# Tensor-product and attention passes: one operand of the widest VectorE operations in PSUM, transposed one-hots compared from broadcast offset rows

## What was changed

In the tensor pass `hot` moves from SBUF to a PSUM bank, and the two banks of `pm` become one. In the attention pass the exponentials are written twice, to a PSUM bank (`ex`), which `weigh` reads, and to `wrow`. `hotT` is no longer a transpose: the weights stage turns the edges' target offsets into rows of int16 in DRAM (`rel_rows`), SyncE loads the row of a group broadcast to all partitions, and VectorE compares it with each partition's own number. `hot_b`, its transposes, their copy and the copy that widened `hot_b` go away, and ScalarE makes `hot` one group ahead instead of three.

```diff
+        T = sh.groups * J
+        chunks = [(at, min(P, T - at)) for at in range(0, T, P)]
+        full = T // P
+        rel = sb("rel_kept", [P, T])
+        rel_row = sb("rel_row", [P, len(chunks), P], I16)
+        pr = ctx.enter_context(nc.psum_tensor("pr", [P, 4, 512], F32))
+        rel_kept = sem("rel_kept")
+        rel_turned = sem("rel_turned")
+        rel_taken = sem("rel_taken")
...
+            sp.wait_ge(rel_taken, START + 1)
+            rows = core.rel_rows.rearrange("g (j p) -> (g j) p", p=P)
+            sp.dma_start(rows[0:full * P, :].rearrange("(c k) p -> k c p", k=P), rel_row[:, 0:full, :]).then_inc(rel_stored, DMA)
+            sp.dma_start(rows[full * P:T, :], rel_row[0:T - full * P, full, :]).then_inc(rel_stored, DMA)
             sp.wait_ge(loaded, START + n * DMA)
...
+            act.wait_ge(rel_turned, START + 1)
+            for c in range(0, len(chunks), 4):
+                n = min(4, len(chunks) - c)
+                if c + n > full:
+                    n -= 1
+                    taken = nc.scalar.copy(rel_row[0:T - full * P, full, :], pr[0:T - full * P, full // 4, full % 4 * P:full % 4 * P + P])
+                if n:
+                    taken = nc.scalar.copy(rel_row[:, c:c + n, :], pr[:, c // 4, 0:n * P].rearrange("k (c p) -> k c p", p=P))
+            taken.then_inc(rel_taken, 1)
             nc.scalar.copy(w.ident_b[:, :], core.ident[:, :])
...
+            for c, (at, k) in enumerate(chunks):
+                turned = nc.tensor.transpose(pr[0:k, c // 4, c % 4 * P:c % 4 * P + P], rel[:, at:at + k], core.ident[:, :])
+            turned.then_inc(rel_turned, 1)
             pe.wait_ge(zeroed, START + 3)
...
@@ -2280,13 +2314,14 @@
         rows = sb("rows", [P, U, J, D])
         raw = sb("raw", [tiles, P * Y])
         y = sb("y", [P, Y, tiles])
-        hot = sb("hot", [P, 2, J, RANGE])
         hoty = sb("hoty", [P, 2, J, Y, RANGE])
         hot_place = sb("hot_place", [P, 2, WIN])
         agg = sb("agg", [P, 2, Y, J, RANGE])
         msg = sb("msg", [P, 2, D])
         ps = [bank(f"ps{i}") for i in range(4)]
-        pm = [bank(f"pm{i}") for i in range(2)]
+        pm = bank("pm")
+        p_hot = bank("p_hot")
+        hot = p_hot[:, 0:2 * J * RANGE].rearrange("p (s j d) -> p s j d", s=2, d=RANGE)
         pw = bank("pw")
         py = bank("py")
         rel_loaded = sem("rel_loaded")
...
-                nc.scalar.copy(msg[:, g.s, :], pm[g.s][:, 0:D]).then_inc(msg_ready[g.s], 1)
+                nc.scalar.copy(msg[:, g.s, :], pm[:, 0:D]).then_inc(msg_ready[g.s], 1)
...
-                pe.wait_ge(msg_ready[s], START + g.n)
+                if g.near(-1):
+                    pe.wait_ge(msg_ready[1 - s], START + g.near(-1).n + 1)
                 for c in range(Y):
-                    last = nc.tensor.matmul(pm[s][:, 0:D], agg[:, s, c, :, :].rearrange("p t d -> p (t d)"), w_mix[:, c, :],
...
+        nc.vector.tensor_tensor(self.line_far[:, :], core.line[:, :], core.order[:, 1:2], ALU.subtract)
...
-        p_hotT = ctx.enter_context(nc.psum_tensor("p_hotT_l2", [P, J, P], BF16))
         p_eT = psum("p_eT", 512)
+        p_ex = psum("p_ex", 512)
+        ex = p_ex[:, 0:2 * Q].rearrange("p (s j h) -> p s j h", s=2, h=H)
...
+                    sp.wait_ge(hotT_made[u - 1], START + t + (u > 0))
+                    sp.dma_start(rel_row[:, :], core.rel_rows[ds(rnd * U + u, 1), :].broadcast_to([P, J * P])).then_inc(row_loaded[u], DMA)
 
...
+            def make_turned_hots(g):
+
+                if g is None:
+                    return
+                dve.wait_ge(row_loaded[g.u], START + g.t * DMA + DMA)
+                if g.near(-2):
+                    dve.wait_ge(scored[g.near(-2).u], START + g.near(-2).t + 1)
+                nc.vector.tensor_scalar(hotT[:, g.s, :, :], rel_row[:, :].rearrange("p (j e) -> p j e", e=P), win.mine[:, :], None,
+                                        ALU.is_equal).then_inc(hotT_made[g.u], 1)
+
...
-                    dve.wait_ge(ex_ready, START + g.near(-2).k + 1)
+                    dve.wait_ge(ex_kept, START + g.near(-2).k + 1)
...
@@ -2923,11 +2979,13 @@
                 wide = [P, J, H, HD]
                 nc.vector.tensor_tensor(wrow[:, s, :, 0:D].rearrange("p j (h c) -> p j h c", h=H),
                                         rows[:, u, :, 0:D].rearrange("p j (h c) -> p j h c", h=H),
-                                        wrow[:, s, :, D:ROW].unsqueeze(3).broadcast_to(wide), ALU.mult).then_inc(weighed[u], 1)
+                                        ex[:, s, :, :].unsqueeze(3).broadcast_to(wide), ALU.mult).then_inc(weighed[u], 1)
 
             with dve.Fori(0, windows) as w_:
                 def step(at):
                     g, nxt, old = at(0), at(1), at(-2)
+                    if g is None and nxt:
+                        make_turned_hots(nxt)
                     add_sources(g)
                     bend_scores(g)
                     run_forward(g, w_)
+                    make_turned_hots(at(2))
...
-
-            def turn_hots(g):
-
-                if g is None:
-                    return
-                pe.wait_ge(hot_b_ready, START + g.k + 1)
-                if g.near(-1):
-                    pe.wait_ge(hotT_ready, START + g.near(-1).k + 1)
-                for j in range(J):
-                    last = nc.tensor.transpose(p_hotT[:, j, :], hot_b[:, g.u, j, :], w.ident_b[:, :])
-                last.then_inc(hot_turned, 1)
...
-                pe.wait_ge(hotT_ready, START + g.k + 1)
+                pe.wait_ge(hotT_made[u], START + g.t + 1)
...
+                    pe.wait_ge(ex_kept, START + g.k + 1)
...
-                    turn_hots(nxt)
                 sum_rows(last, 0, HALF)
                 turn_ends(g)
                 sum_rows(last, HALF, J)
                 turn_carries(g)
                 score_edges(nxt)
                 turn_edges(after)
-                turn_hots(after)
                 turn_scale(last)
...
-                        act.wait_ge(hot_b_ready, START + g.near(-1).k + 1)
+                        act.wait_ge(hot_ready, START + g.near(-1).k + 1)
...
-                if g.near(-U):
-                    act.wait_ge(hot_ready, START + g.near(-U).k + 1)
-                    act.wait_ge(hot_turned, START + g.near(-U).k + 1)
-                nc.scalar.activation(hot_b[:, g.u, :, :], apart[:, :, :], ACT.Relu, scale=-1.0,
-                                     bias=core.one[:, :]).then_inc(hot_b_ready, 1)
-
-            def widen_hots(g):
-                if g is None:
-                    return
-                act.wait_ge(hot_b_ready, START + g.k + 1)
                 if g.near(-2):
                     act.wait_ge(summed, START + g.near(-2).k + 1)
-                nc.scalar.copy(hot[:, g.s, :, :], hot_b[:, g.u, :, :]).then_inc(hot_ready, 1)
-
-            def take_hots(g):
-
-                if g is None:
-                    return
-                if g.near(-2):
-                    act.wait_ge(scored[g.near(-2).u], START + g.near(-2).t + 1)
-                act.wait_ge(hot_turned, START + g.k + 1)
-                nc.scalar.copy(hotT[:, g.s, :, :], p_hotT[:, :, :]).then_inc(hotT_ready, 1)
+                nc.scalar.activation(hot[:, g.s, :, :], apart[:, :, :], ACT.Relu, scale=-1.0,
+                                     bias=core.one[:, :]).then_inc(hot_ready, 1)
...
-                nc.scalar.activation(wrow[:, s, :, D:ROW], diff[:, s, :].rearrange("p (h j) -> p j h", j=J), ACT.Exp).then_inc(ex_ready, 1)
+                nc.scalar.activation(ex[:, s, :, :], diff[:, s, :].rearrange("p (h j) -> p j h", j=J), ACT.Exp).then_inc(ex_ready, 1)
+                nc.scalar.activation(wrow[:, s, :, D:ROW], diff[:, s, :].rearrange("p (h j) -> p j h", j=J), ACT.Exp).then_inc(ex_kept, 1)
...
                 def step(at):
-                    g, nxt, last, ahead = at(0), at(1), at(-1), at(3)
-                    if g is None and nxt:
-                        make_hots(nxt, w_)
-                        make_hots(at(2), w_)
+                    g, nxt, last = at(0), at(1), at(-1)
                     take_edges(nxt)
-                    take_hots(nxt)
-                    copy_rel(ahead, w_)
-                    distances(ahead, 0)
+                    copy_rel(nxt, w_)
+                    distances(nxt, 0)
                     take_sums(last)
                     weights(g)
                     scales(g, w_)
-                    distances(ahead, 1)
-                    hots(ahead)
-                    widen_hots(g)
+                    distances(nxt, 1)
+                    hots(nxt)
```

More of the change, by code:

```diff
@@ L23 @@
 I32 = mybir.dt.int32
+I16 = mybir.dt.int16
 ALU = mybir.AluOpType
@@ L200, in __init__ @@
         self.tops_off = sb("tops_off", [P, 1])
+        self.line = sb("line_no", [P, 1])
+        self.rel_rows = nc.dram_tensor("rel_rows", (sh.groups, J * P), I16, kind="Internal").ap()
         self.passes = sb("passes", [1, 3], I32)
@@ L456, in _ @@
             dve.wait_ge(consts, START + 3)
```

(38 more changed lines are left out.)

## The computation

```python
# layer 1: tensor product of the source row and 9 edge attributes, summed by target
summand = _tensor_product(x[i], edge_attr, [w0, w1, w2, w3, w4])
out = jax.ops.segment_sum(summand, j, num_segments=x.shape[0]) / sqrt(10)

# layer 2: attention with 4 heads of 32
h = (node_features @ W_node.T).reshape(num_nodes, H, HD)
e = (edge_features @ W_edge.T).reshape(num_edges, H, HD)
att = jnp.sum(jnp.concatenate([h[src], h[tgt], e], axis=-1) * a, axis=-1)
att = jnp.where(att > 0, att, 0.2 * att)
m = jnp.maximum(jax.ops.segment_max(att, tgt, num_segments=num_nodes), 0.0)
ex = jnp.exp(att - m[tgt])
denom = segment_sum(ex, tgt) + (num_edges - deg)[:, None] * jnp.exp(-m)
h_prime = segment_sum((ex / denom[tgt])[:, :, None] * h[src], tgt)
```

## The kernel as it stood

| what | value |
| --- | --- |
| time, median of 3 | 7701.18 us |
| the profiled execution, its own time | 7696.72 us |
| its span in the profile | 7694.9 us |
| busy in the span: PE | 4376.7 us (57%) |
| busy: GpSimd (POOL) | 4034.1 us (52%) |
| busy: VectorE (DVE) | 2641.4 us (34%) |
| busy: ScalarE (ACT) | 2318.3 us (30%) |
| tensor pass (from the start of the first `hoty` product to that of the last) | 1314.2 to 3773.8 us |
| attention pass (the same of `weigh`) | 3967.5 to 6677.5 us |

### One profiled run, no edit

The page is one execution under the profiler, slowest core; times in us unless marked ns, Lnnn a source line. Parts: engine busy times, 40 slices in busy tenths (PEclk is TensorE's granted clock), DMA queues, the critical chain, the costliest instruction groups (busy, mean ns, idle before and its releaser), DMA issues. The chain is left out here.

```text
span 7694.9 us, 95341 instructions
## 1 busy us (share of the span) xinstructions
PE 4376.7 (57%) x26942; PEld 3668.9 (48%) x26942; DVE 2641.4 (34%) x8481; ACT 2318.3 (30%) x5406; POOL 4034.1 (52%) x4064
## 2 busy tenths in 40 slices
PE   3288882455655555444436566655555655538883
PEld 2155551455555554444425555545545544425553
DVE  5786554111111111111243333333333333341214
ACT  0234443111111111111134444444444444430002
POOL 0156651666666666556335555555555555336660
PEclk6589995677777777777655555566566566669996
DMA  3133332111111111111112222222222222134441
GB/s 53 31 112 127 141 128 58 44 46 47 49 47 46 46 45 45 43 42 46 30 44 61 57 61 58 60 59 59 59 58 61 57 62 56 40 116 141 144 143 34
DMA packets 363836, 510.13 MB, mean 66 GB/s; under 512 B 200192, under 2 KB 258774, under 8 KB 352657
## 3 DMA queue, kind: packets, MB, share of 16 engines
q0 software_dynamic: 129536, 268.78, 13.2%
q1 hardware_dynamic: 234137, 239.31, 10.1%
HBM read 416.50 MB, written 91.05 MB: 66 GB/s over the span
## 5 line engine op out<-in xcount | busy, mean ns | idle before, releaser
L2744 POOL DMA_INDIRECT rows_l<-table,idx_l x1568 | 1501.0, 957 | 1401.5 <-issue 1029.3
L2386 POOL DMA_INDIRECT rows_l<-table,idx_l x1568 | 1572.6, 1003 | 1050.1 <-issue 789.2
L3030 PE MATMUL p_sum_l<-wrow_l,hot_l 128*128 128x136 f32 x3136 | 791.6, 431 | 1083.6 <-DVE wrow_l L2924 1083.6
L2522 PE MATMUL ps_l<-hoty_l,rows_l 128*128 128x144 f32 x3136 | 708.1, 407 | 1140.9 <-DVE hoty_l L2454 961.1
L3030 PEld LDWEIGHTS p_sum_l<-wrow_l,hot_l 128*128 128x128 f32 x3136 | 719.3, 325 | 1180.3 <-issue 873.5
L2522 PEld LDWEIGHTS ps_l<-hoty_l,rows_l 128*128 128x128 f32 x3136 | 650.2, 291 | 1181.2 <-DVE hoty_l L2454 721.7
L1475 POOL DMA_INDIRECT rows_l<-table,row_idx x896 | 939.4, 1048 | 516.8 <-issue 249.1
L2470 DVE TENSOR_TENSOR acc<-acc,pw_l 128x128 f32 x196 | 56.6, 289 | 2045.0 <-DMA counts_table<-h_nodes 1144.0
L2408 ACT COPY agg_l<-ps_l 128x432 f32<-128x432 f32 (+1 forms) x588 | 276.1, 480 | 1453.2 <-PE ps_l L2522 810.2
L2535 PE MATMUL pm_l<-w_mix,agg_l 128*128 128x128 f32 x3528 | 515.6, 307 | 23.5 <-issue 23.3
L2535 PEld LDWEIGHTS pm_l<-w_mix,agg_l 128*128 128x128 f32 x3528 | 499.9, 224 | 27.0 <-issue 24.1
(11 more groups left out here) (552 smaller groups left out, 6823.1 us busy)
## 6 DMA issues: line engine op xcount, KB each, us to landing
rows_l<-table,idx_l POOLq DMA_INDIRECT x3136
e_l<-in_edge_attr SPq DMA_DIRECT2D x196, 256.0 KB
counts_table<-x_nodes SPq DMA_DIRECT2D x22, 1568.0 KB
x_nodes<-counts_table SPq DMA_DIRECT2D x22, 1568.0 KB
counts_table<-h_nodes SPq DMA_DIRECT2D x21, 1568.0 KB
h_nodes<-counts_table SPq DMA_DIRECT2D x21, 1568.0 KB
rows_l<-table,row_idx POOLq DMA_INDIRECT x896
raw_l<-in_edge_attr SPq DMA_DIRECT2D x49, 144.0 KB
```

Of the source, the lines that this page charges most:

```text
L2386: pool.indirect_dma_start(out=rows[:, u, j, :], out_offset=None, in_=table, in_offset=bass.IndirectOffsetOnAxis(ap=idx[:, u, j:j + 1], axi ...
L2522: last = nc.tensor.matmul(ps[n][:, at:at + Y * RANGE], rows[:, u, t, :], hoty[:, s, t, :, :].rearrange("p c d -> p (c d)"), start=True, st ...
L2744: pool.indirect_dma_start(out=rows[:, u, j, :], out_offset=None, in_=table, in_offset=bass.IndirectOffsetOnAxis(ap=idx[:, u, j:j + 1], axi ...
L3030: last = nc.tensor.matmul(p_sum[:, 0:WROW], hot[:, s, j, :], wrow[:, s, j, :], start=(j == 0), stop=(j == J - 1))
```

## Timing with the edit

New time over old: 1.0895, so slower.

The changed kernel takes 8373.0 us (median of 10 runs, 8350.07 to 8396.16) against 7695.83 us for the kernel before (10 runs): ratio 1.0895, 95% interval 1.0863 to 1.0926. It is 9% slower. Both passes got longer. From the first to the last `hoty` product the tensor pass takes 2865 us (before 2460), from the first to the last `weigh` attention takes 2967 us (before 2710). The other 36 us of the 698 us by which the span grew lie in front of the passes and behind them.

The account below looks back on a forecast made before the run. It took TensorE's late in-order queue to hold up attention and gathers to be near the tensor pass's limit, with no engine saturated. 7701 - 175 - 40 + 8 gave about 7495 us, range 7330 to 7720 us.

Parts of the forecast that it names:

- The late scores are TensorE's in-order queue running late: Attention: VectorE's 6.24 us idle before reducing scores is TensorE running late; removing eight transposes saves about 175 us.
- The gathers of the tensor pass are stretched by VectorE's product with two SBUF inputs: Tensor pass: 1003 ns gathers, against 957 in attention; one-hots in PSUM give back at most 72 us, credited 40.
- The broadcast row is loaded a group ahead.: Attention: the offset row for VectorE's comparison is loaded one group early; no cost was put on it.
- `weigh` keeps its rate from PSUM, the comparison takes 0.8 us or less and is hidden, the weights stage costs 5 to 10 us.: Attention: `weigh` stays 1.21 us, the added comparison is mostly hidden behind it; offset rows in the weights stage add 5 to 10 us.
- The other side: Attention: TensorE not late, comparison unhidden at 0.8 us a group, 157 us more; about 7825 us; slower by over 1%: 0.12.

## Afterwards

### Why the prediction was wrong

I forecast 7495 us (7330 to 7720) and gave "slower" 12%; the kernel took 8373 us. The main cause is that TensorE's completion signals are held back while GpSimd issues gathers one after another, and both halves of the change made this worse. With the tensor pass's one-hots put back in SBUF the kernel took 7933 us (440 us less), with four buffers for the offset rows instead of one 8082 us (291 us less). With both it took 7663 us, 0.8% from the 7603 us of the kernel before beside it. With one wait added, by which GpSimd lets each group's eight gathers land before it goes on, the changed kernel took 7360 us.

- *"The late scores are TensorE's in-order queue running late; eight transposes less in it give 175 us."* This step failed: attention took 2967 us instead of 2710, 257 us more where 175 us less were forecast. The wait was there, but it ended with the gathers. In the kernel before, the scores' signal came 1.9 us behind the end of a run's eighth gather. In the changed kernel with four row buffers, which has no transposes, it still came 1.87 us behind it. That kernel's attention took 2690 us against 2710 us before: with the added comparison in it, the missing transposes gave 20 us. Where the gathers were made to pause in both kernels, the change's attention took 2413 us against 2494 us, 81 us.
- *"The gathers of the tensor pass are stretched by VectorE's product with two SBUF inputs, and PSUM gives back 40 us."* The first half was right (1003 to 945 ns), the conclusion had the wrong sign: the pass got 405 us longer. GpSimd's time for the gathers was not what the pass waited for. The stretching was useful. A useless product with both inputs in SBUF, 1.35 us a group, brought the gathers back to 994 ns and the kernel from 8373 to 7989 us, on a chip where the kernel before took 7603 us instead of 7696. TensorE's signals that came over 8 us late in this pass were 58 before the change, 194 after it and 90 with the useless product. The Trainium skill, "SBUF — State Buffer", section "Who interferes with whom", says that a VectorE instruction with two SBUF inputs contends with a GpSimd instruction that reads SBUF; the 995 ns with the one-hots back in SBUF against the 945 ns agree.
- *"The broadcast row is loaded a group ahead."* True, and it missed the cost, which the forecast put at nothing. With one buffer SyncE can't run a round ahead, the index loads queue behind the row loads, and GpSimd waited up to 12.9 us for indices and then issued sixteen gathers in a row. Four buffers took 277 us off attention. The late indices cost through the gathers that they bunch: with the single buffer still there and the gathers made to pause, attention took 2413 us.
- *"`weigh` keeps its rate from PSUM, the comparison takes 0.8 us or less and is hidden, the weights stage costs 5 to 10 us."* The first two held: 1210 ns and 480 ns, and attention was no longer than before with the comparison in it, once there were four row buffers. The third can't be told: the tensor pass starts 9 us later, but its start differs by 15 us between two kernels that are the same up to there (1314 us in the kernel before, 1299 us in the same kernel with the wait for landing).
- *The other side*, 7825 us, had the comparison unhidden as its mechanism. It was hidden; the time was lost through the gathers, and even that figure was 548 us short.

What the change was for does work once the gathers pause: 7360 us with it, 7514 us without it.

### What to carry to other kernels

When several engines wait for TensorE and the profile names nobody ("remote") while TensorE's matmuls are recorded as long done, put the end of that wait beside GpSimd's gathers before you call TensorE slow; taking work off TensorE did little for it here (20 us where 175 us were forecast). A change that lets gathers follow each other more tightly, by removing a conflict or by delaying their index loads so that they bunch, can cost more than it saves. Try a wait for landing after each group of gathers: here it took 2% off the kernel before (7514 us against 7674) and 12% off the kernel after (7360 us against 8373).

### What the runs showed of the hardware

- Outside runs of gathers TensorE's signals came some 14 ns (median) after the recorded end of the matmul, and up to 14.7 us late in a run of gathers of the changed kernel's tensor pass. Held signals then came close together: in attention of before, five signals of matmuls whose recorded ends lie 2.9 us apart (5512.71 to 5515.64 us) came between 5518.10 and 5518.33 us. So the matmuls had mostly been done, and only their signals were held.
- What holds the signals is not shown: whether it is the issuing of gathers or their landing was not told apart. In the traces the last landing of a run lies 1.3 to 1.6 us behind the end of its last gather. Of the held signals that came behind a run, the median lies 0.2 to 1.8 us behind that landing, by the pass and the kernel; others came in the middle of a run.
- The Trainium skill, "SBUF — State Buffer", section "Who interferes with whom", says that TensorE never waits for another engine at the SBUF ports. No run here contradicts that of the ports; but in these runs TensorE's signals do depend on what GpSimd does, and one wait on GpSimd alone was worth 1013 us (8373 to 7360 us).
- A wait added to the engine that feeds a pass, with nothing taken away, made both passes shorter in the changed kernel (2865 to 2405 us, and 2967 to 2413 us).
